# One fold pair a chunk over two tiles, and the shared A and the bias rounded between lora_A's copies

**Profiler page.** One profiled execution on the slowest core, in us unless ns is written; L12 is line 12 of the kernel. 1 busy time (PEld: TensorE's weight loads), 2 busy tenths in 40 slices (PEclk: granted clock), 3 DMA queues, 4 the chain that ended last, 5 costly groups with the idle time before them and its releaser, 6 DMA issues.

```text
span 569.0 us, 8484 instructions
## 1 busy us (share of the span) xinstructions
PE 554.2 (97%) x3286; PEld 490.7 (86%) x3286; DVE 387.9 (68%) x611; ACT 292.0 (51%) x500; POOL 81.3 (14%) x139
## 2 busy tenths in 40 slices
PE   3999999999999999999989999999999999999998
PEld 2999888888888888888968899999999999999997
DVE  7997999999679999644478945545655445555322
ACT  3987367549336933364458944443544343544110
POOL 5884121221111132140100000000000000000000
PEclk9999999999999999999999999999999999999999
DMA  8941054333422358777464786646433455332311
GB/s 305 371 148 75 0 156 140 112 112 99 152 95 98 112 163 272 239 250 252 157 184 112 211 198 151 159 153 173 145 112 112 138 143 164 112 111 75 107 42 75
DMA packets 52359, 85.17 MB, mean 150 GB/s; under 512 B 5198, under 2 KB 38350, under 8 KB 52064
## 3 DMA queue, kind: packets, MB, share of 16 engines
q1 hardware_dynamic: 51984, 80.44, 46.4%
q0 software_dynamic: 336, 4.19, 2.2%
HBM read 42.67 MB, written 31.47 MB: 130 GB/s over the span
## 4 chain that ended last, share of the span: by engine, by line
PE 86%; DVE 9%; ACT 2%; DMA 1%; issue 1%; SPq 1%; DVEq 0%; ACTq 0%
PE acc L1425 21%; PE acc L1427 21%; PE acc L1426 21%; PE side L1450 4%; PE tp L1425 3%; PE tp L1427 3%; PE tp L1426 3%; PE tp L1402 3%; DMA w_nat<-in_L_attn_weight_dram 1%; PE side L1547 1%; PE acc L1646 1%; PE side L1534 1%; DVE d_lo L1003 1%; DVE right L1108 1%; DVE rtmp L1108 1%
## 5 line engine op out<-in xcount | busy, mean ns | idle before, releaser
L1425 PE MATMUL acc<-w_hi,d_hi 128*128 128x512 f32 (+3 forms) x672 | 247.5, 368 | 0.2
L1427 PE MATMUL acc<-w_hi,d_lo 128*128 128x512 f32 (+3 forms) x672 | 241.2, 359 | 0.0
L1426 PE MATMUL acc<-w_lo,d_hi 128*128 128x512 f32 (+3 forms) x672 | 240.7, 358 | 0.0
L1427 PEld LDWEIGHTS acc<-w_hi,d_lo 128*128 128x128 f32 x672 | 126.3, 188 | 18.7
L1425 PEld LDWEIGHTS acc<-w_hi,d_hi 128*128 128x128 f32 x672 | 126.6, 188 | 11.4 <-DVE d_lo L1003 1.1
L1426 PEld LDWEIGHTS acc<-w_lo,d_hi 128*128 128x128 f32 x672 | 126.6, 188 | 10.2
L1026 DVE STREAM_TRANSPOSE dT<-q_t 128x1024 f32<-128x1024 f32 x20 | 45.9, 2297 | 10.4 <-DMA q_t<-d_t 10.0
L619 POOL TENSOR_TENSOR ltmp<-c_im,lead 128x1024 f32<-128x1024 f32 x15 | 31.5, 2101 | 147.0 <-DVE left L1132 106.9
L784 ACT ACTIVATE kst<-side 128x512 f32<-128x512 f32 x32 | 18.9, 598 | 55.3 <-PE side L1450 55.2
L742 ACT ACTIVATE d_t<-h_t,sc 128x1024 f32<-128x1024 f32 x20 | 24.9, 1243 | 39.6 <-DVE sc L1051 39.5
L1425 PE MATMUL tp<-w_hi,d_hi 128*128 128x256 f32 x160 | 45.0, 282 | 0.0
(11 more groups left out here) (197 smaller groups left out, 808.9 us busy)
## 6 DMA issues: line engine op xcount, KB each, us to landing
q_t<-d_t SPq DMA_DIRECT2D x80, 128.0 KB, 3.4
out_dram<-h_t SPq DMA_DIRECT2D x19, 512.0 KB, 3.8
taps<-kst SPq DMA_DIRECT2D x16, 512.0 KB, 4.1
h_t<-taps SPq DMA_DIRECT2D x16, 512.0 KB, 3.3
mid_x<-h_t SPq DMA_DIRECT2D x16, 512.0 KB, 3.9
h_t<-mid_x SPq DMA_DIRECT2D x16, 512.0 KB, 4.7
m_nat<-in_L_attn_mask_dram SPq DMA_DIRECT2D x8, 512.0 KB, 7.7
w_nat<-in_L_attn_weight_dram SPq DMA_DIRECT2D x8, 512.0 KB, 6.7
```

What stands on the lines that cost most here:

```text
L1425: mm(dst, l_hi, r_hi, start=start, stop=False)
L1426: mm(dst, l_hi, r_lo, start=False, stop=False)
L1427: return mm(dst, l_lo, r_hi, start=False, stop=stop)
```

**Starting point.**

- time, median of 3 runs: 571.77 us (570.61 to 572.21)
- the profiled execution: its own time: 570.8 us
- its span in the profile: 569.0 us
- TensorE (PE) busy: 554.2 us, 97% of the span
- VectorE (DVE) busy: 387.9 us, 68%
- ScalarE (ACT) busy: 292.0 us, 51%
- GpSimd (POOL) busy: 81.3 us, 14%
- chain that ended last, by engine: PE 86%, DVE 9%, ACT 2%, DMA 1%

**Task.**

```python
h = _L0_tok_ref(log_dt, x, B, inv_A_real, A_imag, 1024)          # [16, 128, 1024]
h = jnp.concatenate([h, txt], axis=1)                            # [16, 160, 1024]
w_masked = weight * elem_mask                                    # 32 x 32 blocks of [1024, 1024]
h = h + jnp.einsum('bsk,nk->bsn', _layernorm(h), w_masked)

# second half: _L0_ffn_ref(_layernorm(h), ...)
base_out = jnp.matmul(x, kernel) + bias
A_eff = jnp.einsum('bn,nri->bri', gate, lora_A)                  # 16 loras of rank 32, gated per batch
B_eff = jnp.einsum('bn,nor->bor', gate, lora_B)
delta = jnp.einsum('bor,btr->bto', B_eff, jnp.einsum('bri,bti->btr', A_eff, x_flat))
delta = delta + jnp.einsum('or,btr->bto', lora_B_shared, jnp.einsum('ri,bti->btr', lora_A_shared, x_flat))
h = h + base_out + delta
```

**Patch.**

- TensorE: in tile 17 the steps k = 6 and k = 7 issued two folds each (4 and 5, 6 and 7). Now each step from k = 2 on issues one, and folds 6 and 7 follow the first two chunks of tile 18.
- VectorE: the additions of folds 6 and 7 move to tile 18, before and after `refine(17)`; `newton(T1)` moves ahead of them.
- ScalarE: the first two chunks of the second weight (`weight_hi(0)` and `weight_hi(1)`, chunks 4 and 5) wait for their own folds in place of all eight; `weight_hi(0)` goes ahead of `normal(T1)`. The rounding of the shared A and of the bias, which came ahead of lora_A's eight copies, now follow the second and the fourth copy.

```diff
--- before.py
+++ after.py
@@ -830,10 +830,12 @@
                     S.activation(bs_st[0:3 * RANK, :].rearrange("r (o c) -> r c o", c=OPB)[:, 4 * b:4 * b + 4, :],
                                  side[b][0:3 * RANK, :].rearrange("r (c o) -> r c o", c=4), ACT.Copy).then_inc(bshi_ok, 1)
 
-            def shared_hi2():
+            def shared_a():
                 act.wait_ge(as_in, 48)
                 S.activation(as_st[0:3 * RANK, :, :], as_raw[0:3 * RANK, :].rearrange("r (k j) -> r j k", j=KC),
                              ACT.Copy).then_inc(ashi_ok, 1)
+
+            def bias_hi():
                 act.wait_ge(bias_in, 16)
                 S.activation(bias_h[96:97, :], bias_r[96:97, :], ACT.Copy).then_inc(bihi_ok, 1)
 
@@ -858,9 +860,10 @@
                 j = W2_ORDER[n]
                 if n == 0:
                     act.wait_ge(w2_in, 64)
-                    act.wait_ge(fd_ev, 2 * KC)
                     act.wait_ge(bi_out, 32)
                     act.wait_ge(bg_ps, UPS)
+
+                act.wait_ge(fd_ev, 2 * (j + 1) if n < 2 else 2 * KC)
                 if j == 0:
                     act.wait_ge(up_out[0], 64)
                 S.activation(w2_hi[:, j, :], w2_raw[:, j, :], ACT.Copy).then_inc(w2_hi_ok, 1)
@@ -871,8 +874,8 @@
                     stats(g - 1)
                 if g == T1 - 2:
                     stats(g)
+                    weight_hi(0)
                     normal(T1)
-                    weight_hi(0)
                     weight_hi(1)
                 if g in WAVES:
                     waves(WAVES[g], ("decay", "low"))
@@ -887,9 +890,12 @@
                 if g in WAVES:
                     waves(WAVES[g], ("mid", "high"))
                 if g == T1 - 4:
-                    shared_hi2()
                     for j in range(KC):
                         down_out(j)
+                        if j == 1:
+                            shared_a()
+                        if j == 3:
+                            bias_hi()
                 if g == T1 - 3:
                     for n in range(UPS):
                         up_hi(n)
@@ -1290,11 +1296,13 @@
                     dve.wait_ge(w2_in, 64)
                     split_fold(0)
                     up_lo(3)
-                    for j in range(1, KC):
+                    for j in range(1, 6):
                         split_fold(j)
+                    newton(T1)
                 if g == T1 - 2:
+                    split_fold(6)
                     refine(g - 1)
-                    newton(T1)
+                    split_fold(7)
                     newton(g)
                     weight_lo(0)
                     weight_lo(1)
@@ -1591,9 +1599,11 @@
                             tile_transposes(g + 1)
                         if k < UPS:
                             b_gating(k)
-                        for j in {2: (0,), 3: (1,), 4: (2,), 5: (3,), 6: (4, 5), 7: (6, 7)}.get(k, ()):
-                            fold(j)
+                        if k >= 2:
+                            fold(k - 2)
                     elif g == T1 - 2:
+                        if k < 2:
+                            fold(6 + k)
                         if k == 4:
                             pe.wait_ge(fd_ev, 2 * KC)
                             tile_transposes(g + 1)
```

**Outcome.** The kernel now needs 0.61% less time.

| | before | after |
|---|---|---|
| time, median of 5 runs each | 570.61 us (570.57 to 572.21) | 567.63 us (567.23 to 567.99) |
| ratio | | 0.9939, 95% interval 0.9928 to 0.9950 |
| span of the profiled execution | 569.0 us | 565.8 us |
| TensorE (PE) busy | 554.2 us | 553.0 us |

The change makes the kernel 0.61% faster, about 3.5 us by the ratio (interval 2.9 to 4.1 us). The two medians lie 3.0 us apart (their quotient is 0.9948; the ratio is an estimate from all the runs and not this quotient), and the two profiled spans 3.1 us (568.96 and 565.82 us before rounding).

The account below looks back on a forecast made before the run. TensorE was taken as the bound; 0.70 us for ScalarE's stop plus 2.32 us for the doubled folds less 0.1 us for the last fold gave about 2.9 us; 571.8 less 2.9 is 568.9 us, range 567.5 to 571.0.

Parts of the forecast that it names:

- The doubled folds: Two steps of tile 17 with two fold pairs each: each loses 1.16 us, one pair a step gains 2.3 us.
- the last fold: Fold 7, moved into tile 18: may wait for VectorE to add the fold before it; 0.1 us allowed as loss.
- ScalarE's stop: Tile 16's gating products: TensorE's wait while ScalarE rounds shared A and bias before copying out goes, gaining 0.70 us.
- The way to a slower time: Last tile: VectorE's extra additions delay its input's low half, tile starts some 5 us late, about 574 us; slower 0.03.

**Why the prediction had the right cause and too small a gain.**

The main cause: TensorE is the bound in this part of the kernel, and the change takes away three stops of it. One was behind ScalarE, which rounded the shared A and the bias before it copied out the gating products (they make the gated lora_A in tile 16). Two were at steps with two folds in a row (a fold is a pair of products of the shared A and B, one for each of two PSUM banks, which VectorE adds into the second weight). Between the transposes of the shared B in tile 16 and the transposes of tile 19's input the kernel before took 52.35 us and the changed one 49.10 us, 3.25 us less, while the stretch behind kept its 265.9 us. Two parts carry it: with the rest of the change kept and the rounding of the shared A and bias put back, that stretch was 50.08 us, so one fold pair a step is worth 2.27 us; with only that rounding moved it was 51.33 us, so that move is worth 1.02 us. The sum is 3.29 us. A small reordering that came with the spacing, `newton(T1)` ahead of the last two additions on VectorE, was not run by itself.

The forecast was 568.9 us in a range from 567.5 to 571.0, a gain of 2.9 us. Measured were a median of 567.63 us and a ratio of 0.9939, about 3.5 us.

**The doubled folds: right.** I said that a doubled step loses 1.16 us, because the second pair waits for VectorE to free its two banks, and that one pair a step lets VectorE keep up, 2.3 us in all less 0.1 us for the last fold. The spacing was worth 2.27 us, and the last fold cost 0.53 us in place of 0.47. With one doubled step put back, that step lost 1.17 us. The second pair of a doubled step in the kernel before (timeline of TensorE), its matmuls (PE) and the weight load of its second product (PEld):

```profile
291.77 1.10 PE L1560 MATMUL tp<-bs_st,as_st 96*128 96x512 f32 x2 [0.54 <-DVE w_raw L1189]
292.36 0.19 PEld L1560 LDWEIGHTS tp<-bs_st,as_st 96*128 96x128 f32 x1 [0.41 <-DVE w_raw L1189]
```

The same gap twice on the engine that should be full comes near to what the Trainium skill, on the page Perfetto Trace Analysis, section Optimization Strategy, calls consistent bubbles, which "can mean there isn't enough SBUF/PSUM for the next tile to be allocated". The trace agrees as to the banks (TensorE waited 0.54 and 0.55 us until VectorE had read them), but the cure was no further bank: the same two suffice when a chunk's products stand between two pairs.

**ScalarE's stop: the step that failed.** The cause was right and the size was not: the term of 0.70 us in the sum measured 1.00 us. The prediction took it from the list of waits, while it took the price of the doubled folds from start times. By start times the stopped stretch is longer. Three gating products before (timeline of TensorE):

```profile
257.50 0.55 PE L1534 MATMUL side<-g,q_t 128*128 128x64 f32 x4
...
260.65 0.66 PE L1534 MATMUL side<-g,q_t 128*128 128x64 f32 x4 [0.70 <-ACT w_raw L847]
...
263.04 0.56 PE L1534 MATMUL side<-g,q_t 128*128 128x64 f32 x4
```

From 257.50 to 263.04 it is 5.54 us; the same three after the change start at 257.61 and 262.15, which is 4.54 us. So the stop cost 1.00 us: 0.70 us are listed as idle, 0.17 us lie under the modelled end of the matmul before it, and 0.13 us come from the slower restart behind it. With only this rounding moved the stretch between the two transposes fell by 1.02 us, and with it alone put back it rose by 0.98 us over the whole change. The doubled folds show a gap between the views too: 1.1 us are listed for both, 2.3 us were lost. In part it has another reason there. The second product of the late pair waits as well, until VectorE has added the other half: it starts 0.59 us behind the first (292.36 against 291.77 above), where a whole clean pair takes 0.47 us, and the list has no line for this wait. The Trainium skill says on the page Perfetto Trace Analysis, section Identifying the Most-Contended Engine, that matmul busy time is not a good measure of how close TensorE is to its limit, because pipelined matmuls look smaller in the trace. The trace agrees that it is a poor measure, but here it erred the other way: TensorE's busy time fell by 1.2 us (554.2 to 553.0 us) while 3.25 us of stops went, as part of each stop had been booked as work.

**The start and the range: too tight.** I subtracted the 2.9 us from 571.77 us, the median of three runs. Two further runs brought the median of the kernel before to 570.61 us, and 19 others had one of 571.38 us. From 570.61 us the ratio gives 570.61 x 0.9939 = 567.1 us, under my lower end of 567.5 us; the measured median, 567.63 us, is 0.1 us above it. That the two medians lie 3.0 us apart, close to the forecast 2.9 us, is luck: by start times the sum was 0.3 us short. The kernel before alone spreads from 570.57 to 572.21 us, 1.6 us, and a range that ends 1.4 us under the forecast had no room for both that spread and a term 0.3 us too small. The spread comes at least in part from the head of the kernel, ahead of what was changed: in the profiles of six kernels (before, after and four variants with parts of the change) the transposes of the shared B started between 250.54 and 251.46 us, though the code up to there computes the same in the same order.

**The way to a slower time: not taken.** I feared that VectorE, with two more additions in tile 18, would bring the low half of the last tile's input late. It ended at 303.32 us, TensorE began that tile at 304.90 us, and 1.6 us were left.

**The weight chunks: worth nothing that shows.** The prediction left out of its sum that the second weight's first chunks no longer wait for all folds. With that part undone the time was 567.79 us against 567.63 us, with the same ratio of 0.9939, and the stretch between the transposes was 49.08 us against 49.10 us, though ScalarE began the first of those chunks 6.5 us later: it had stood idle there, and TensorE listed no wait for the weight either way.

**What to carry to other kernels.**

Price a stop of the bounding engine by start times, from the last undisturbed operation to the first one that is back in step, and compare with the same stretch undisturbed; the idle time in a list of waits was 70% of the true price for one stop here and under half for two others. Side work that shares few buffers belongs one piece between two pieces of main work, as far apart as its consumer needs: here two in a row stalled although the average pace fits (an estimate from the rows: eight additions of 1.28 us are 10.2 us, and six steps of 1.87 us with one clean pair each and two further pairs of 0.47 us would take about 12.2 us). And a list of waits still shows where to look: here the part of the change that touched no listed wait of TensorE bought nothing.

**What the runs showed of the hardware.**

TensorE came back slower from a stop: in the kernel before, the group of small gating matmuls right behind the listed wait of 0.70 us took 0.92 us from its start to the next product's (260.65 to 261.57), where the group ahead of it, undisturbed, took 0.81 us (257.50 to 258.31). The first weight loads of the two groups (PEld, timeline of the kernel before) show one difference:

```profile
257.27 0.64 PEld L1534 LDWEIGHTS side<-g,q_t 128*128 128x128 f32 x4
...
260.65 0.52 PEld L1534 LDWEIGHTS side<-g,q_t 128*128 128x128 f32 x4 [1.14 <-ACT w_raw L847]
```

The undisturbed group's first weight load started 0.23 us ahead of its first matmul (257.27 against 257.50); behind the stop the load had waited for ScalarE too, and both started at 260.65. That this lost head start is the whole cause is likely and was not tried; the granted clock was at full speed in this stretch.
